# A changed order of copies, block products and weight sums in a fused two-layer kernel

### What is the reference?

```python
def _L1_ffn_ref(x, gate_w, base_w, base_b, lora_A, lora_B):
    gate_logits = jnp.einsum('bsd,ed->bse', x, gate_w)
    weights, selected = jax.lax.top_k(gate_logits, K)
    weights = jax.nn.softmax(weights.astype(jnp.float32), axis=2).astype(x.dtype)
    result = jnp.einsum('bsd,od->bso', x, base_w) + base_b
    w_full = jnp.sum(jax.nn.one_hot(selected, E, dtype=x.dtype) * weights[..., None], axis=2)
    low = jnp.einsum('bsd,erd->ebsr', x, lora_A)
    lora_out = jnp.einsum('ebsr,eor,bse->bso', low, lora_B, w_full)
    result = result + SCALING * lora_out
    return result
...
x = x + _L0_ffn_ref(_L0_cond_ref(x, ...), ...)
x = x + _L1_ffn_ref(_L1_cond_ref(x, ...), ...)   # _L1_cond_ref: grouped convolution of 9 taps
```

### What does the change do?

- On ScalarE, in each pair, the copy of the first block product (into `v_sum`) moves ahead of `high_y_sum(1)`, and in the first pair ahead of `high_ht` of tile 9 as well.
- On TensorE, the block product of `y_sums(1)` and `w_sums(1)` into bank 1 changes places with the product of `y_sums(3)` into bank 4. The semaphores, VectorE's reads of both banks, and GpSimd's order of splits and additions follow it.
- On VectorE, the weight sum `sum_w(2)` moves from the end of tile 8's step to tile 9's, behind the gates of tile 8 and the first half of tile 10's evacuation.

```diff
--- before.py
+++ after.py
@@ -643,7 +643,7 @@
                 pool.wait_ge(s_raw, 4 * q + 3)
                 add_y(4, a12, y_sum_raw(2), ALU.subtract)
                 pool.wait_ge(s_raw, 4 * q + 4)
-                for i in (2, 3, 1, 4):
+                for i in (2, 1, 3, 4):
                     split_y_sum(i, q)
                 residual(n, 1)
                 residual(n + 1, 1)
@@ -651,8 +651,9 @@
                 pool.wait_ge(u_ready, 2 * q + 1)
                 add_to_res(res[:, 0, HB:HB + SUMMED], u_sum)
                 pool.wait_ge(u_ready, 2 * q + 2)
+                add_to_res(res[:, 1, 0:SUMMED], v_sum)
+                pool.wait_ge(fifth_added, q + 1)
                 add_to_res(res[:, 1, HB:HB + SUMMED], v_sum)
-                add_to_res(res[:, 1, 0:SUMMED], v_sum)
 
 
         @block.scalar
@@ -833,12 +834,13 @@
                 if q == 0:
                     weigh(n - 1, 1)
                     split_y(n + 1, 1, range(2))
+                else:
+                    act.wait_ge(u_added, 3 * q)
+                act.wait_ge(first_product, q + 1)
+                nc.scalar.copy(v_sum, psB[:, 0, 0:SUMMED]).then_inc(first_copied, 1)
+                if q == 0:
                     high_ht(n - 1, 1)
                 high_y_sum(1, q)
-                act.wait_ge(first_product, q + 1)
-                if q:
-                    act.wait_ge(u_added, 3 * q)
-                nc.scalar.copy(v_sum, psB[:, 0, 0:SUMMED]).then_inc(first_copied, 1)
                 high_y_sum(3, q)
                 weigh(n, 1)
                 high_y_sum(2, q)
@@ -1139,21 +1141,22 @@
                     if n == STEPS:
                         split_w(4, 1)
                     low_ht(n - 1, lay0)
+                    w11, w21, w12, w22 = (w_raw(i) for i in (1, 4, 3, 2))
+                    if n == FIRST - 1:
+                        dve.wait_ge(t_raw, 2)
+                        sum_w(2, w22, w_raw(1))
                     evacuate_conv(n + 1, 1)
                     add_rest(n - 1)
                     if n == STEPS:
                         split_w(6, 1)
                     split_y(n + 1, 1, range(2))
                     emit(n - 1, lay0)
-                    w11, w21, w12, w22 = (w_raw(i) for i in (1, 4, 3, 2))
                     if n == STEPS:
                         dve.wait_ge(w_hi, 2 * KT)
                         dve.wait_ge(w_lo, len(LOW_W[0]) + len(LOW_W[1]))
                         dve.wait_ge(w_lo_pool, len(LOW_W_POOL[0]) + len(LOW_W_POOL[1]))
                         sum_w(1, w12, w11)
                         sum_w(3, w22, w12)
-                        dve.wait_ge(t_raw, 2)
-                        sum_w(2, w22, w_raw(1))
                     else:
                         dve.wait_ge(t_raw, 3)
                         sum_w(4, w21, w_raw(2))
@@ -1197,19 +1200,18 @@
                 if more:
                     evacuate_conv(n + 2, 1)
                     split_y(n + 2, 1, range(1))
-                dve.wait_ge(sum_product, 4 * q + 2)
-                nc.vector.tensor_tensor(v_sum, psB[:, 4, 0:SUMMED], v_sum, ALU.add).then_inc(u_ready, 1)
                 low_ht(n + 1, 1)
                 if more:
                     split_y(n + 2, 1, range(1, 2))
                 add_rest(n)
+                add_rest(n + 1)
+                dve.wait_ge(sum_product, 4 * q + 2)
+                corner = res[:, 1, HB:HB + SUMMED]
+                nc.vector.tensor_tensor(corner, psB[:, 1, 0:SUMMED], corner, ALU.add).then_inc(fifth_added, 1)
                 if more:
                     evacuate_conv(n + 3, 0)
-                add_rest(n + 1)
                 dve.wait_ge(sum_product, 4 * q + 3)
-                dve.wait_ge(u_added, 3 * q + 2)
-                corner = res[:, 1, HB:HB + SUMMED]
-                nc.vector.tensor_tensor(corner, psB[:, 1, 0:SUMMED], corner, ALU.add).then_inc(fifth_added, 1)
+                nc.vector.tensor_tensor(v_sum, psB[:, 4, 0:SUMMED], v_sum, ALU.add).then_inc(u_ready, 1)
                 if more:
                     evacuate_conv(n + 3, 1)
                 dve.wait_ge(half_up, 3 * q + 1)
@@ -1217,12 +1219,12 @@
                 emit_half(n, 0, q)
                 dve.wait_ge(half_up, 3 * q + 2)
                 dve.wait_ge(rest_added, n + 2)
-                dve.wait_ge(u_added, 3 * q + 3)
+                dve.wait_ge(u_added, 3 * q + 2)
                 emit_half(n + 1, 0, q)
                 if more:
                     split_y(n + 3, 1, range(2))
                 dve.wait_ge(half_up, 3 * q + 3)
-                dve.wait_ge(fifth_added, q + 1)
+                dve.wait_ge(u_added, 3 * q + 3)
                 emit_half(n + 1, 1, q)
                 dve.wait_ge(sum_product, 4 * q + 4)
                 emit_half(n, 1, q, 1 if more else 2)
@@ -1537,18 +1539,20 @@
                 product(4, y_sums(2), w_sums(2)).then_inc(sum_product, 1)
                 if more:
                     convolve(n + 2, 1)
+                if q == 0:
+                    pe.wait_ge(t_lo_pool, 1)
+                else:
+                    pe.wait_ge(half_emitted, 4 * (q - 1) + 4)
                 pe.wait_ge(s_lo, 4 * q + 2)
-                pe.wait_ge(u_ready, 2 * q + 1)
-                if q == 0:
-                    pe.wait_ge(t_lo_pool, 2)
-                product(4, y_sums(3), w_sums(3), start=False).then_inc(sum_product, 1)
+                product(1, y_sums(1), w_sums(1)).then_inc(sum_product, 1)
                 turn(n + 1)
                 if more:
                     convolve(n + 3, 0)
-                if q:
-                    pe.wait_ge(half_emitted, 4 * (q - 1) + 4)
+                if q == 0:
+                    pe.wait_ge(t_lo_pool, 2)
                 pe.wait_ge(s_lo, 4 * q + 3)
-                product(1, y_sums(1), w_sums(1)).then_inc(sum_product, 1)
+                pe.wait_ge(u_ready, 2 * q + 1)
+                product(4, y_sums(3), w_sums(3), start=False).then_inc(sum_product, 1)
                 if more:
                     convolve(n + 3, 1)
                 half_up_product(n, 0).then_inc(half_up, 1)
```

### Where does the old version spend its time?

The page is one execution under the profiler, slowest core; times in us unless marked ns, Lnnn a source line. Parts: engine busy times, 40 slices in busy tenths (PEclk is TensorE's granted clock), DMA queues, the critical chain, the costliest instruction groups (busy, mean ns, idle before and its releaser), DMA issues.

```text
span 287.3 us, 5442 instructions; the slowest of 8 cores (285.3 to 287.3 us)
## 1 busy us (share of the span) xinstructions
PE 278.3 (97%) x1693; PEld 270.2 (94%) x1693; DVE 171.1 (60%) x445; ACT 74.2 (26%) x159; POOL 157.5 (55%) x209
## 2 busy tenths in 40 slices
PE   8999999999999999999999989989999999999975
PEld 7899999999999999999999979979999999999974
DVE  0599346848476574634566967687656146653543
ACT  2488421111211110216531043231011210123000
POOL 3099940565432653334429895176850797336970
PEclk9999999999999999999999999999999999999998
DMA  6999593552051406847760670885455860045004
GB/s 168 302 326 302 149 300 136 163 135 66 32 166 44 156 1 159 220 136 136 158 181 14 184 121 0 194 166 123 121 116 128 191 172 0 2 118 177 2 0 146
DMA packets 30907, 38.85 MB, mean 135 GB/s; under 512 B 10576, under 2 KB 21408, under 8 KB 30880
## 3 DMA queue, kind: packets, MB, share of 16 engines
q1 hardware_dynamic: 30560, 38.03, 49.9%
q10 hardware_dynamic: 320, 0.48, 0.6%
HBM read 30.11 MB, written 8.40 MB: 134 GB/s over the span
## 4 chain that ended last, share of the span: by engine, by line
PE 90%; DVE 5%; issue 3%; ACT 1%; DVEq 0%; ACTq 0%
PE psB L1285 31%; PE psB L1477 14%; PE psT L1264 9%; PE psB L1389 9%; PE psB L1467 9%; PE psT L1248 4%; PE psB L1311 4%; PE psT L1318 3%; PE psB L1503 3%; DVE stage L1090 1%; DVE Ylo L916 1%; PE psB L1248 1%; PE psB L1298 0%; DVE small L1049 0%; DVE small L1052 0%
## 5 line engine op out<-in xcount | busy, mean ns | idle before, releaser
L1285 PE MATMUL psB<-Whi,Yhi 128*128 128x384 f32 (+2 forms) x192 | 45.7, 346 | 0.0
L1285 PE MATMUL psB<-Whi,Ylo 128*128 128x384 f32 (+2 forms) x192 | 44.5, 340 | 0.0
L1285 PE MATMUL psB<-Wlo,Yhi 128*128 128x384 f32 (+2 forms) x192 | 44.4, 339 | 0.0
L505 POOL TENSOR_TENSOR Wlo<-stage,Whi 128x290 fp32r<-128x290 f32 (+1 forms) x28 | 30.4, 1121 | 14.3 <-DVE weighted_low L1066 9.1
L1285 PEld LDWEIGHTS psB<-Whi,Ylo 128*128 128x128 f32 x192 | 34.9, 188 | 0.0
L518 POOL TENSOR_TENSOR res<-X,bias 128x256 f32<-128x256 f32 x28 | 19.7, 736 | 27.6 <-DVE outb L951 14.3
L1285 PEld LDWEIGHTS psB<-Wlo,Yhi 128*128 128x128 f32 x192 | 34.8, 189 | 0.0
L1285 PEld LDWEIGHTS psB<-Whi,Yhi 128*128 128x128 f32 x192 | 34.1, 189 | 0.8
L1264 PE MATMUL psT<-taps,conv_x 128*128 128x128 f32 x256 | 31.1, 275 | 0.0
L1264 PEld LDWEIGHTS psT<-taps,conv_x 128*128 128x128 f32 x256 | 30.6, 192 | 0.1
L527 POOL TENSOR_TENSOR res<-res,bias 128x256 f32<-128x256 f32 x32 | 26.2, 853 | 2.2 <-DMA res<-x_scratch 2.2
(11 more groups left out here) (196 smaller groups left out, 571.5 us busy)
## 6 DMA issues: line engine op xcount, KB each, us to landing
stage<-in_l0w SPq DMA_DIRECT2D x8, 580.5 KB, 14.4
stage<-in_l1w SPq DMA_DIRECT2D x8, 580.0 KB, 7.9
x_scratch<-outb SPq DMA_DIRECT2D x8, 512.0 KB, 3.9
conv_x<-x_scratch SPq DMA_DIRECT2D x16, 256.0 KB, 5.6
res<-x_scratch SPq DMA_DIRECT2D x8, 512.0 KB, 6.9
conv_x<-x_scratch SPq DMA_DIRECT2D x16, 254.0 KB, 7.0
X<-in_x SPq DMA_DIRECT2D x7, 512.0 KB, 5.2
out<-outb SPq DMA_DIRECT2D x11, 256.0 KB, 2.9
```

The costliest lines, as they stand in the source:

```text
L505: last = pool.tensor_tensor(Wlo[:, k, piece], stage[:, k, piece], as_f32(Whi[:, k, piece]), ALU.subtract)
L1285: last = mm(psB[:, 3 * par + b, 0:cols], y, w[:, k, BANK0[b]:BANK0[b] + cols], start=(k == 0 and y is yh and w is Whi), stop=(k == KT - 1 ...
```

### How fast was the old version?

| what | value |
|---|---|
| time, median of 3 | 288.83 us (288.74 to 288.97) |
| profiled execution: its time, its span | 288.99 us, 287.3 us |
| spans of the 8 cores | 285.3 to 287.3 us |
| TensorE busy | 278.3 us, 97% of the span |
| VectorE busy | 171.1 us, 60% |
| GpSimd busy | 157.5 us, 55% |
| ScalarE busy | 74.2 us, 26% |
| TensorE's granted clock | full speed in all slices but the first |
| chain that ended last | TensorE 90%, VectorE 5%, issue 3%, ScalarE 1% |

### What was expected?

TensorE, busy for 97% of the span, was taken to bound the kernel; idle stretches of 1.3, 1.4 and 1.5 us, 4.2 us together, led to 4.0 us subtracted: 288.83 - 4.0 = 284.8 us, range 284.2 to 286.4.

### What happened to the run time?

The kernel now needs 1.2% less time.

| | time, median | ratio to before, 95% interval |
|---|---|---|
| before | 288.88 us (288.74 to 288.97, 4 runs) | |
| changed | 285.53 us (285.12 to 285.55, 4 runs) | 0.9881 [0.9864, 0.9898] |

The change gains 3.35 us. The profiled execution took 285.55 us, and its slowest core spans 283.6 us; before it was 288.99 us and 287.3 us.

What follows compares the result with a forecast made beforehand.

Steps and rivals of the forecast that it cites:

- first wait: Tile 9's base product waits 1.3 us for tile 8's weighted gates; moving one subtraction starts them about 1.2 us earlier.
- Second wait: TensorE before the second product, first product's copy late behind tile 9's row cast on ScalarE; copying ahead gains 1.4 us.
- Third wait: Last pair: product adding to bank 4 waits for VectorE's read; the fifth product, 2.11 us, now fills the 1.5 us.
- The cause given: For tile 8's gates: VectorE is in three weight-block subtractions until 165.66 us; one costs 2.1 us.
- New tight place: Tile 9's emission must end before TensorE's third product of the first pair, 1.4 us earlier; 0.4 of 1.8 us left.
- GpSimd's low parts: Low parts of the weight sums come about 4 us later, but GpSimd idles over 9 us before tile 10's sums.
- The two GpSimd additions before the last emissions: Named as a new tight place in the changed kernel, with over 1 us left.

### Why was the prediction right in the main, half right on its first wait, and 0.65 us too high in its gain?

**What set the outcome.** TensorE bounds this kernel, and on its slowest core it idled three times in the second layer, for 1.3, 1.4 and 1.5 us, waiting for another engine. All three waits are gone from every core, and TensorE's own work is unchanged (278.3 and 278.4 us busy). The forecast was 284.8 us, 4.0 us less; measured was 285.53, 3.35 us less. The time came from the three waits, as one part after the other showed: with the copy moved alone the kernel gained 1.41 us, with the products exchanged alone 1.64 us, with the weight sum moved alone 0.85 us. The prediction's three terms add to 4.1 or 4.2 us; it subtracted 4.0 and names nothing for the rest.

- *Second wait: the copy of the first product, ahead of tile 9's row cast, gains 1.4 us.* It held. The copy now runs at 189.05 us and TensorE goes from the turn to the second product with no wait.
- *Third wait: the fifth product of 2.11 us fills the 1.5 us for which VectorE is held by tile 15's gates.* It held. TensorE's stretch of the last pair became 1.77 us shorter, the recorded wait and the longer product behind it. Of that, 1.64 us reached the time with the exchange made alone: the cores' spans lost 1.82 us, but the time of a run lay about 0.2 us further above its slowest span.
- *First wait: the gates start 1.2 us earlier, nearly the whole wait of 1.3 us.* This is the step that missed, in its cause and in its size. The gates started 2.2 us earlier against TensorE, not 1.2: the prediction took 164.33 us for the end of tile 8's product and so for the earliest start of the gates, but that product ended at 162.74 us, and what ends at 164.33 is the first eighth of tile 9's. The wait went, but it was worth 0.85 us when the sum was moved alone and 0.77 us when it was put back into the changed kernel. The prediction read one core, the slowest, and took its wait for everyone's. It was 1.2 to 1.3 us on three cores of eight, 0.2 and 0.4 us on two and absent on three, among these the two that ran latest until then. A wait that only some cores have is worth what the slowest core loses by it beyond the next, not its length: the slowest span was 287.3 us, while core 0, without the wait, stood at 286.8. By this one execution that is 0.5 us, by the timed runs 0.8; the average core's span fell by 0.72 us.
- The cause given, VectorE held by three subtractions, was half of it. With all three left ahead of the gates and only GpSimd's work (the addition to tile 9's residual, and the low parts behind it) held back until the gates were done, the gates took 3.2 us in place of up to 4.8, no core waited, and the kernel gained 0.93 us, as much as by the move. The wait needed both, the late start and GpSimd's company: with the subtraction moved and GpSimd's work beside the gates, they took 4.39 us on one core and no wait followed. The Trainium skill, in "SBUF — State Buffer", section "Who interferes with whom", has it that a VectorE instruction with two inputs in SBUF contends with a GpSimd instruction that reads SBUF. By that rule, the trace agrees: the SCALAR_TENSOR_TENSOR of the gates, both of whose inputs lie there, took 0.58 us beside GpSimd's addition and 0.23 us without it, and the RECIPROCAL, with one, 0.17 us in both. Two inputs are not the whole of it here: a TENSOR_SCALAR and a CAST with one such input slowed too, from 0.28 to 0.46 us and from 0.17 to 0.45. Nor is every operation slowed: on the core whose residual began at 166.88 us, a TENSOR_SCALAR at 167.47 took 0.23 us, where it took 0.52 on the slowest core.
- *New tight place: the emission of tile 9 must end before the product into bank 3, with 0.4 us left.* Named, but taken as free. The prediction had TensorE 1.4 us earlier; it came 1.62 us earlier, and 0.15 us was left before the end of the turn. The product's first weight load needs the bank 0.27 us before that. So TensorE paused 0.11 us and the product behind took 2.34 us for 2.10, 0.35 us together. With VectorE's low part of the fourth weight sum moved so that the emission ended earlier, the pause went.
- *GpSimd's low parts come about 4 us later and cost nothing.* On core 1 they began at 172.42 us in place of 168.30, and no wait followed. But they also took longer, 11.5 us for 8.0, and GpSimd's idle time ahead of tile 10's sums shrank from 9.43 to 0.71 us. So the step held, but with 0.71 us left, where the prediction's 9 us less a delay of 4 would leave 5.
- *The two GpSimd additions before the last emissions, with over 1 us left.* They cost TensorE nothing. VectorE now idles 0.37 and 0.29 us for them, off TensorE's path.

Two errors of opposite sign thus met, and that the total came within 0.65 us owes something to it. By the chain the three waits were worth 1.45, 1.62 and 1.77 us, 0.6 us more than their recorded lengths; the first counts only in part for the time of the slowest core, and a new pause took 0.35 us back. With 0.85 for the first, 0.85 + 1.62 + 1.77 - 0.35 = 3.89 us; 3.35 us was measured, 3.49 against the later and larger set of runs of the kernel before.

The spans of the cores show where the other 0.4 us lie. The span of the average core (the mean over eight cores and all runs) fell by 3.98 us (286.69 to 282.71), and by 1.31, 1.82 and 0.72 us with the copy, the exchange or the weight sum alone, 3.85 us together: there the parts add up. Two things took from it in the time. In every run with the exchange, the time lies 1.92 to 2.05 us above the slowest span, in every run without it 1.60 to 1.86 us: 0.2 us outside the spans, of open cause. And in the four runs of the changed kernel the slowest core was 0.74 us above the average one, before 0.54; in four runs that may be chance.

### What carries over to other kernels?

Before a wait is priced, look it up on every core: where the time is that of the slowest core, a wait that only some cores have is worth about the distance to the next core, and one whose length differs between cores of the same program depends on something that differs between them, here a load's landing. A wait can have two causes, of which either one removed is enough; the busy time of the same small operations on a core that waits and on one that doesn't shows whether a neighbour engine slows them. And when waits are taken away, TensorE comes earlier at everything behind them by their full cost; here a slack of 1.8 us, reckoned at 0.4 afterwards, was not enough. And a part's gain is read more finely from the average core's span over all runs than from the median time: 3.85 and 3.98 us agree, where the times leave 0.4 us open.

### What did the runs show of the hardware?

- A pause of TensorE costs more than it lasts: the twelve matmuls behind a pause of 0.08 to 1.5 us took 2.33 to 2.35 us, 2.10 to 2.12 otherwise. The first matmul takes 0.41 us behind the pause and 0.42 without it; without it, it starts 0.24 us before the turn in front of it ends, by the profile (199.22 against 199.46 us), and that overlap is what the pause loses.
- Gate operations on 8 columns took up to two and a half times as long beside GpSimd's additions: 0.58 for 0.23 us, 0.46 for 0.28 us, and the chain of a tile's gates 4.84 for 3.21 us; in one execution, on one core, 5.24 us.
- The cores of the same program come apart before their first mixing product (12.66 to 13.79 us in the kernel before), and this distance of 1.1 us is still there at tile 7's turn (150.75 to 151.92 us), with no wait recorded in between on any core.
